# Language-model tower on one core: the order of the work around block 1, the place of one tanh, and the loading of the projection weights

## The chip, the cores and the metric

One core of a Trainium2 chip runs the whole program. The metric is the device time of one execution in microseconds (us); the time given for a kernel is the median of several runs. Inside the core TensorE (PE in the rows) multiplies, VectorE (DVE), ScalarE (ACT) and GpSimd (POOL) do the elementwise work, SyncE (SP) issues most loads and stores. GpSimd issues the gathers.

## The reference

8192 tokens (32 x 256 ids below 128) go through three stages, all in float32, with d = 512:

```
t  = rmsnorm(rmsnorm(emb[id]) * norm_weight @ proj_weight.T)
xi, gate = split(layernorm(t) @ w_in.T)              # 2 x 1024 channels
c  = causal depthwise conv(xi, 4 taps) + conv_b
h1 = t + (silu(c) * D * silu(gate)) @ w_out.T
a  = gelu(round(layernorm(h1) @ W1.T / 0.1) * 0.1)   # 2048 channels
out = h1 + a @ W2.T
```

The ids take only 128 values, so everything up to `xi` and `gate` is a table of 128 rows: one row for each id, four tap tables, one gate table, one token table.

## The kernel before, in words

**Tables.** The kernel first computes the 128-row tables. TensorE multiplies the scaled embedding with the projection (L997 to L1002), turns the centred result (L1006), and makes four 512-column halves of the table with `table(0)`, `table(2)`, `table(1)`, `table(3)` (L1008 to L1011), each of which waits for its quarter of w_in (`win_in`, L987). `keep_warm` runs matmuls on constants whose result nobody reads. VectorE makes the tap tables from them (`tap_table`, L727 to L731), then the one-hot columns (L850) on which TensorE's first look-ups wait (L1125).

**Blocks.** The tokens are 16 blocks (NB) of 512, each of four tiles (TT) of 128. For a block, TensorE does three phases: `mix` (four tiles, 24 matmuls each, L1027: the output projection), `ffn_up` (eight pairs of 16 matmuls, L1051) and `ffn_down` (four tiles of 32 matmuls, L1069). Its order is up(0), then for each n: mix(n), down(n-1), up(n) (L1156 to L1161). Operands are split in a high and a low float16 half, made by ScalarE and VectorE in turn. A mix tile t of 2 or more waits until VectorE has taken the tile two before it out of PSUM (`h1_done`, L1019). A pair p of 2 or more waits until ScalarE has quantised the pair two before it (`quant_done`, L1047).

**Orders by hand.** Every engine runs its list as it is written. Blocks 0 and 1 get their taps by one-hot look-ups on TensorE (`look_up`, `look_up_gate`); from block 2 on POOL gathers table rows from DRAM (`gather_z`, `gather_taps`, `gather_gate`) and VectorE adds the taps (`add_taps`, L789: three adds of 1.2 us in line). While block n is in mix and down, the other engines run `conv_and_norm(n)`: `layer_stats` (L810 to L815, takes the mix out of PSUM), `layer_norm` (L824) with the reciprocal root from POOL between them (`layer_rstd`, L450 and L452), `xn_lo`, and for block m = n + 1 the steps `add_taps`, `tanh` (ScalarE, L586), `silu` (L794), `gate` (L800), `h_lo` (L804). SP issues the transposes of both. While block n is in up, ScalarE runs `quantise` (L603) and two `gelu` halves (L608, L612) for each pair, VectorE `act_lo` (L834); the second gelu half of pair p waits for `act_lo` of pair p - 2 (L611). `add_taps(n + 2, 1)` stands behind `act_lo(n, 1)` (L960).

**Around block 0's mix.** VectorE's list at L868 to L898 alternates `part_lo` (low halves of the weights, 2.3 us each, L745), `looked_gate` (L769), `layer_stats`, `layer_norm` and `turned_lo` (L778). TensorE's list at L1133 to L1151 puts the turns of the normalised tiles (`turn_xn`, L978) between the mixes and the look-ups of block 1. `low_known` says whether the low halves of W1 and W2 are all zero; TensorE loads that flag (L1150) to choose its branch.

**Loads.** SP issues in order: emb_cols, norm_weight, proj_weight (1 MB), emb_table (L271 to L274), the quarters of w_in with the conv weights, bias and D between them (L289 to L295), the ids and the first weight quads.

Of the kernel before, what the change touches and what calls it, by code (L numbers as in the profile page):

```python
# [5 lines left out]
def lm_tower(nc, tap_ids, seq_ids, emb_table, emb_cols, norm_weight, proj_weight, w_in, w_out, conv_w, conv_b, skip_d, w1, w2, out):  # L6
# [13 lines left out]
    NB = TOK // BT  # L20
# [15 lines left out]
    with ctx:  # L36
# [101 lines left out]
        staged = [sem(f"staged{i}") for i in range(6)]  # L138
        proj_in = sem("proj_in")
        win_in = [sem(f"win_in{i}") for i in range(4)]  # L140
# [129 lines left out]
        def _(sp):  # L270
            sp.dma_start(cols_t, emb_cols).then_inc(cols_in, 16)  # L271
            sp.dma_start(nw, norm_weight).then_inc(out_slot_dma[1], 16)
            sp.dma_start(proj_t, proj_weight).then_inc(proj_in, 16)
            sp.dma_start(emb, emb_table).then_inc(out_slot_dma[0], 16)  # L274

# [75 lines left out]
        def _(pool):  # L351
# [112 lines left out]
            gather_taps(2, 1)  # L464
            gather_taps(2, 2)

            for n in range(1, NB):
                m = n + 1
                conv = m < NB
                more = m + 1 < NB  # L470
                if conv:
                    gather_gate(m, 1)
                layer_rstd(n, 0)
                if conv:
                    gather_z(m, 2)
                layer_rstd(n, 1)
                if conv:
                    gather_gate(m, 2)
                    gather_z(m, 3)
                layer_rstd(n, 2)  # L480
                if conv:
                    gather_taps(m, 3)
                layer_rstd(n, 3)
                if conv:
                    gather_gate(m, 3)
                if more:
                    gather_z(m + 1, 0)
                    gather_taps(m + 1, 0)
                    gather_gate(m + 1, 0)
                if more:  # L490
                    gather_z(m + 1, 1)
                    gather_taps(m + 1, 1)
                if conv:
                    for t in range(TT):
                        gather_residual(m, t)
                if more:
                    gather_taps(m + 1, 2)

        @block.scalar
        def _(act):  # L500
            act.wait_ge(consts_done, 3)
            nc.scalar.activation(low_sq[:, 0:1], minus_half[:, :], ACT.Gelu_apprx_tanh)
# [160 lines left out]

            def conv_and_norm(n, conv, more):
                m = n + 1
# [13 lines left out]
                if conv:  # L679
                    tanh(m, 3)  # L680
                    h_hi(m, 3)
                if more:
                    tanh(m + 1, 0)

            def activate(n):
                for p in range(NP):
                    quantise(n, p)
                    gelu(n, p)

            conv_and_norm(1, True, True)  # L690
            activate(1)
            with act.Fori(0, NB - 4) as b:
                conv_and_norm(b + 2, True, True)
                activate(b + 2)
            conv_and_norm(NB - 2, True, False)
            activate(NB - 2)
            conv_and_norm(NB - 1, False, False)
            activate(NB - 1)

        @block.vector  # L700
        def _(dve):
# [169 lines left out]
            looked_silu(1, 1)  # L871
            part_lo(2)
            looked_gate(1, 1)
            layer_stats(0, 0, 0)
            part_lo(3)
            layer_norm(0, 0, 0)
            layer_stats(0, 0, 1)
# [32 lines left out]

            add_taps(2, 1)

            def conv_and_norm(n, slot_b, slot_n, conv, more):
                b, m = n - 1, n + 1
                if conv:
                    silu(m, 0)
                    gate(m, 0)
                layer_stats(n, slot_n, 0)
                if conv:
                    silu(m, 1)  # L920
                    h_lo(m, 0)
                layer_stats(n, slot_n, 1)
                layer_norm(n, slot_n, 0)
# [38 lines left out]

            with dve.Fori(0, NB - 3) as b:
                slot_b = dve.snap((b % 2) * TT)
                slot_n = dve.snap(((b + 1) % 2) * TT)
                conv_and_norm(b + 1, slot_b, slot_n, True, True)
                activations(b + 1, True)
            for n in (NB - 2, NB - 1):
# [6 lines left out]
        def _(pe):  # L975
# [20 lines left out]
            pe.wait_ge(consts_done, 1)  # L996
            keep_warm(16)  # L997
            pe.wait_ge(proj_in, 16)
            pe.wait_ge(cols_scaled, KD)
            for k in range(KD):  # L1000
                mm = nc.tensor.matmul(py[0], cols_nw[:, k, :], proj_t[:, k, :], start=(k == 0), stop=(k == KD - 1))
            mm.then_inc(proj_done, 1)  # L1002
# [140 lines left out]
            turn_xn(2)  # L1143
            look_up(1, 3)
            pe.wait_ge(low_squared, LOW_QUADS)
            pe.wait_ge(h1_done, TT - 1)
            nc.tensor.matmul(pm[0][0:1, 0:LOW_QUADS], ones[:, :], low_sq[:, :], start=True, stop=True).then_inc(low_reduced, 1)
            turn_xn(3)
            pe.wait_ge(low_known, 1)
            no_low = pe.value_load(low_flag[0:1, 0:1], min_val=0, max_val=1)  # L1150
            look_up_gate(1, 3)  # L1151

# [69 lines left out]
```

## Time and profile before

| | us |
|---|---|
| median of 3 runs | 1298.32 (1298.31 to 1303.06) |
| the profiled execution, its own time | 1297.6 |
| its span, first to last instruction | 1295.8 |
| TensorE busy | 1280.8 (99% of the span) |
| VectorE, ScalarE, POOL busy | 830.3, 603.4, 493.9 |
| mean granted TensorE clock | 0.999 of full speed |

The span is 1.8 us shorter than the profiled execution's own time, and that is 0.7 us under the median. The mean clock is 0.999 over the whole span, so a fall of the clock can only have been short.

### The profile page before, as it was taken

What the parts mean: (1) busy time and instruction counts of PE and PEld (TensorE: products, weight loads), DVE (VectorE), ACT (ScalarE), POOL (GpSimd) and SP (SyncE); (2) the same over time, 40 slices, a digit from 0 to 9 for tenths busy, and PEclk for the clock granted to TensorE, in tenths of its full rate; (3) what the DMA queues carried; (4) which work ended last, traced back from release to release, by engine and by line L of the source; (5) the groups of instructions that cost most, each with busy time, mean ns of one, the idle gap of its engine ahead of it and who ended that gap; (6) DMA issues with size and microseconds to landing.
All of it is one profiled execution on the core that took longest, in us unless ns stands there. A gap on an engine that the chain in (4) does not pass through costs nothing.

```text
span 1295.8 us, 15928 instructions
## 1 busy us (share of the span) xinstructions
PE 1280.8 (99%) x5879; PEld 578.8 (45%) x5879; DVE 830.3 (64%) x920; ACT 603.4 (47%) x622; POOL 493.9 (38%) x500
## 2 busy tenths in 40 slices
PE   8999899999999999999999999999999999999998
PEld 3444344444444444444444444444444444444444
DVE  4887957667585666758666675866657586663321
ACT  3878254362725427272543727345272634527061
POOL 1132653435455244544524353452525444240100
PEclk9999999999999999999999999999999999999999
DMA  9733994949779495977949597694949869580200
GB/s 375 304 114 128 256 265 114 274 149 244 206 195 269 112 236 188 241 216 180 283 106 254 172 235 227 170 284 110 268 154 243 228 166 247 146 219 0 49 16 34
DMA packets 242414, 248.75 MB, mean 192 GB/s; under 512 B 190675, under 2 KB 190803, under 8 KB 240342
## 3 DMA queue, kind: packets, MB, share of 16 engines
q0 software_dynamic: 45440, 163.60, 41.1%
q1 hardware_dynamic: 196950, 84.85, 29.3%
q8 instruction: 12, 0.20, 0.1%
q14 instruction: 12, 0.10, 0.0%
HBM read 183.63 MB, written 19.67 MB: 157 GB/s over the span
## 4 chain that ended last, share of the span: by engine, by line
PE 89%; DMA 3%; DVE 3%; ACT 2%; issue 1%; POOL 1%; SPq 1%; DVEq 0%; ACTq 0%
PE py L1069 32%; PE pf L1051 32%; PE pm L1027 24%; DMA w1t<-in_L_attn_w_in_dram 1%; DMA h_t<-th 1%; PE pf L1087 1%; ACT a_t L603 1%; ACT act L612 1%; ACT a_t L608 0%; DVE zbuf L789 0%; DVE zbuf L764 0%; ACT h_t L568 0%; SPq L330 0%; DVE zbuf L769 0%; PE pm L989 0%
## 5 line engine op out<-in xcount | busy, mean ns | idle before, releaser
L1051 PE MATMUL pf<-xn_t,w1t 128*128 128x512 f16 x2048 | 444.8, 379 | 0.1
L1069 PE MATMUL py<-w2t,a_t 128*128 128x512 f16 x2048 | 444.6, 379 | 0.0
L1027 PE MATMUL pm<-wot,h_t 128*128 128x512 f16 x1536 | 336.5, 380 | 3.4 <-DVE h L810 3.4
L834 DVE TENSOR_TENSOR a_t<-act,a_t 128x1024 f16<-128x1024 f32 x128 | 156.3, 1224 | 238.2 <-ACT act L612 238.1
L1051 PEld LDWEIGHTS pf<-xn_t,w1t 128*128 128x128 f16 x2048 | 200.3, 98 | 242.0 <-ACT a_t L603 0.8
L1069 PEld LDWEIGHTS py<-w2t,a_t 128*128 128x128 f16 x2048 | 200.4, 98 | 241.6
L789 DVE TENSOR_TENSOR zbuf<-zbuf,tapbuf 128x1024 f32<-128x1024 f32 x168 | 205.5, 1223 | 70.6 <-DMA tapbuf<-tap_rows,ids 66.2
L400 POOL DMA_INDIRECT tapbuf<-tap_rows,ids x168 | 201.8, 1201 | 93.5 <-DVE zbuf L789 51.0
L1027 PEld LDWEIGHTS pm<-wot,h_t 128*128 128x128 f16 x1536 | 150.6, 98 | 185.9 <-DVE h L810 3.9
L586 ACT ACTIVATE th<-zbuf 128x1024 f32<-128x1024 f32 x56 | 59.0, 1053 | 247.8 <-DVE zbuf L789 138.3
L603 ACT ACTIVATE a_t<-pf 128x1024 int16<-128x1024 f32 x128 | 130.6, 1020 | 87.5 <-PE pf L1051 87.4
L400 POOL DMA_INDIRECT gbuf<-gate_rows,ids x56 | 56.0, 1000 | 240.0 <-DVE zbuf L800 232.5
L400 POOL DMA_INDIRECT zbuf<-tap_rows,ids x56 | 63.9, 1142 | 218.6 <-DVE th L804 209.2
L608 ACT ACTIVATE a_t<-a_t 128x1024 f16<-128x1024 int16 x128 | 135.4, 1058 | 4.1
L612 ACT ACTIVATE act<-a_t 128x1024 f32<-128x1024 int16 x128 | 133.3, 1041 | 0.0
L590 ACT ACTIVATE th<-zbuf 128x1024 f16<-128x1024 f32 x56 | 59.2, 1057 | 134.5 <-DVE zbuf L800 134.5
L596 ACT ACTIVATE act<-act 128x512 f16<-128x512 f32 x60 | 37.8, 630 | 156.7 <-DVE act L824 127.8
L400 POOL DMA_INDIRECT resid<-tok_rows,ids x64 | 76.8, 1199 | 42.5 <-DMA ids<-in_x_dram 23.5
L840 DVE SCALAR_TENSOR_TENSOR out_sb<-py,h 128x512 f32<-128x512 f32 x64 | 43.5, 684 | 60.3 <-PE py L1069 47.4
L794 DVE SCALAR_TENSOR_TENSOR zbuf<-th,zbuf 128x1024 f32<-128x1024 f32 x56 | 68.7, 1227 | 13.1 <-ACT th L586 13.1
L800 DVE TENSOR_TENSOR zbuf<-gbuf,zbuf 128x1024 f32<-128x1024 f32 x56 | 68.5, 1223 | 4.4
L804 DVE TENSOR_TENSOR th<-zbuf,th 128x1024 f16<-128x1024 f32 x56 | 68.1, 1217 | 1.1 <-ACT th L590 1.1
(123 smaller groups left out, 513.1 us busy)
## 6 DMA issues: line engine op xcount, KB each, us to landing
out_dram<-out_sb SPq DMA_DIRECT2D x64, 256.0 KB, 5.6
a_t<-in_L_ffn_W_dram SPq DMA_DIRECT2D x6, 1024.0 KB, 7.1
w1t<-in_L_attn_w_in_dram SPq DMA_DIRECT2D x4, 1024.0 KB, 16.4
tapbuf<-tap_rows,ids POOLq DMA_INDIRECT x168, 6.1
h<-in_L_attn_conv_w_dram SPq DMA_DIRECT2D x1, 2048.0 KB, 12.9
a_t<-in_L_attn_w_out_dram SPq DMA_DIRECT2D x2, 1024.0 KB, 24.4
tap_rows<-w2t SPq DMA_DIRECT2D x4, 512.0 KB, 12.1
xn_t<-act SPq DMA_TRANSPOSE x120, 4.2
```

Source lines behind the costliest of these rows:

```text
L400: nc.gpsimd.indirect_dma_start(out=dst, out_offset=None, in_=table, in_offset=bass.IndirectOffsetOnAxis(ap=ids[:, lag, g:g + 1], axis=0)). ...
L603: nc.scalar.activation(quant(p), pf[p % 2][:, :, :], ACT.Copy, scale=QUANT / (S_XN * S_W)).then_inc(quant_done, 1)
L608: nc.scalar.activation(a_t[:, 0, 2 * p:2 * p + 2, :], quant(p), ACT.Gelu_apprx_tanh, scale=1.0 / QUANT).then_inc(gelu_done, 1)
L612: nc.scalar.activation(act32[:, p % 2, :, :], quant(p), ACT.Gelu_apprx_tanh, scale=1.0 / QUANT).then_inc(gelu_done, 1)
L789: nc.vector.tensor_tensor(zt, zt, tapbuf[:, j - 1, :], ALU.add).then_inc(tap_added, 1)
L794: nc.vector.scalar_tensor_tensor(zt, th[:, t % 2, :], 1.0, zt, ALU.add, ALU.mult).then_inc(u_done, 1)
L800: nc.vector.tensor_tensor(zt, gbuf[:, :], zt, ALU.mult).then_inc(h_done, 1)
L804: nc.vector.tensor_tensor(hh[:, t % 2, 1, :], zbuf[:, t % 2, :], hh[:, t % 2, 0, :], ALU.subtract).then_inc(h_lo_done, 1)
L834: nc.vector.tensor_tensor(a_t[:, 1, 2 * p:2 * p + 2, :], act32[:, p % 2, :, :], a_t[:, 0, 2 * p:2 * p + 2, :], ALU.subtract).then_inc(a_lo ...
L1027: mm = nc.tensor.matmul(pm[t % 2][:, :], h_t[:, s, k, t * P:(t + 1) * P], wot[:, w, k, :], start=(k == 0 and s == w), stop=(k == KI - 1 an ...
L1051: mm = nc.tensor.matmul(pf[p % 2][:, j, :], w1t[:, w, k, cols], xn_t[:, s, k, :], start=(k == 0 and w == s), stop=(k == KD - 1 and (w, s) ...
L1069: mm = nc.tensor.matmul(py[t % 2][:, :], a_t[:, s, k, tile], w2t[:, w, k, :], start=(k == 0 and s == w), stop=(k == KF - 1 and (s, w) == p ...
```

## The change

Five edits, none of which changes what is computed.

1. Start. proj_weight is loaded in four quarters with a semaphore each, and TensorE multiplies quarter k once it and the k-th scaled column block are there. norm_weight and emb_table are issued from ScalarE's queue, ahead of its first wait. The first `keep_warm` has 12 matmuls for 16.
2. Block 0, VectorE: `layer_stats(0, 0, 0)` goes ahead of `looked_gate(1, 1)`, and `layer_norm(0, 0, 0)` ahead of `part_lo(3)`.
3. Block 0, TensorE: the one-row reduction for the flag goes ahead of `look_up(1, 3)`, and the load of the flag ahead of `turn_xn(3)`.
4. Block 1: VectorE's `add_taps(2, 1)` moves from ahead of `conv_and_norm(1)` into it, behind both `layer_stats`; the first `layer_stats` goes to the front. On POOL `gather_taps(2, 2)` moves behind `layer_rstd(1, 1)` and ahead of `gather_z(2, 2)`. VectorE's block 1 is written out ahead of its loop, which has one turn less.
5. All blocks 1 to 13: ScalarE's `tanh(n + 2, 0)` moves from the end of `conv_and_norm(n)` to behind `gelu(n, 3)` in the up phase.

```diff
@@ sync
-            sp.dma_start(nw, norm_weight).then_inc(out_slot_dma[1], 16)
-            sp.dma_start(proj_t, proj_weight).then_inc(proj_in, 16)
-            sp.dma_start(emb, emb_table).then_inc(out_slot_dma[0], 16)
+            for k in range(KD):
+                sp.dma_start(proj_t[:, k, :], proj_weight[:, k, :]).then_inc(proj_in[k], 16)
@@ gpsimd
             gather_taps(2, 1)
-            gather_taps(2, 2)
...
+                if n == 1:
+                    layer_rstd(n, 0)
                     gather_gate(m, 1)
-                layer_rstd(n, 0)
-                if conv:
+                    layer_rstd(n, 1)
+                    gather_taps(m, 2)
                     gather_z(m, 2)
-                layer_rstd(n, 1)
+                else:
...
@@ scalar
+            act.dma_start(nw, norm_weight).then_inc(out_slot_dma[1], 16)
+            act.dma_start(emb, emb_table).then_inc(out_slot_dma[0], 16)
             act.wait_ge(consts_done, 3)
...
                     tanh(m, 3)
                     h_hi(m, 3)
-                if more:
-                    tanh(m + 1, 0)
...
+            def activate(n, more):
                 for p in range(NP):
                     quantise(n, p)
                     gelu(n, p)
+                    if more and p == 3:
+                        tanh(n + 2, 0)
@@ vector
             part_lo(2)
+            layer_stats(0, 0, 0)
             looked_gate(1, 1)
-            layer_stats(0, 0, 0)
+            layer_norm(0, 0, 0)
             part_lo(3)
-            layer_norm(0, 0, 0)
             layer_stats(0, 0, 1)
...
-            add_taps(2, 1)
-
             def conv_and_norm(n, slot_b, slot_n, conv, more):
                 b, m = n - 1, n + 1
-                if conv:
+                if isinstance(n, int) and n == 1:
+
+                    layer_stats(n, slot_n, 0)
                     silu(m, 0)
                     gate(m, 0)
-                layer_stats(n, slot_n, 0)
-                if conv:
+                    layer_stats(n, slot_n, 1)
+                    add_taps(m, 1)
+                    h_lo(m, 0)
                     silu(m, 1)
-                    h_lo(m, 0)
-                layer_stats(n, slot_n, 1)
+                else:
...
@@ tensor
-            keep_warm(16)
-            pe.wait_ge(proj_in, 16)
-            pe.wait_ge(cols_scaled, KD)
+            keep_warm(12)
             for k in range(KD):
+                pe.wait_ge(proj_in[k], 16)
+                pe.wait_ge(cols_scaled, k + 1)
                 mm = nc.tensor.matmul(py[0], cols_nw[:, k, :], proj_t[:, k, :], start=(k == 0), stop=(k == KD - 1))
...
             turn_xn(2)
-            look_up(1, 3)
             pe.wait_ge(low_squared, LOW_QUADS)
             pe.wait_ge(h1_done, TT - 1)
             nc.tensor.matmul(pm[0][0:1, 0:LOW_QUADS], ones[:, :], low_sq[:, :], start=True, stop=True).then_inc(low_reduced, 1)
-            turn_xn(3)
+            look_up(1, 3)
             pe.wait_ge(low_known, 1)
             no_low = pe.value_load(low_flag[0:1, 0:1], min_val=0, max_val=1)
+            turn_xn(3)
             look_up_gate(1, 3)
```

## Rows read from the trace of the kernel before

**Rows 1.** The page, part 1: busy time of TensorE.

```profile
PE 1280.8 (99%) x5879; PEld 578.8 (45%) x5879; DVE 830.3 (64%) x920; ACT 603.4 (47%) x622; POOL 493.9 (38%) x500
```

**Rows 2.** What TensorE waited for, whole run: total us, times, longest.

```profile
PE pm L1027 <- DVE h L810: 3.4, 1, 3.4
...
PE pm L1113 <- issue: 0.9, 1, 0.9
```

**Rows 3.** TensorE in order of time, first 32 us: start, duration, operation, idle before.

```profile
7.89 3.70 PE L1001 MATMUL py<-h_t,act 128*128 128x512 f32 x8 [1.67 <-DMA h_t<-n_L_tok_proj_weight_dram]
...
18.58 3.67 PE L989 MATMUL py<-w1t,resid 128*128 128x512 f32 x8
23.11 3.70 PE L989 MATMUL pm<-w1t,resid 128*128 128x512 f32 x8 [0.86 <-DMA w1t<-in_L_attn_w_in_dram]
```

**Rows 4.** VectorE in order of time: the second tap table.

```profile
26.96 2.07 DVE L727 SCALAR_TENSOR_TENSOR w2t<-pm,scalars,h 128x512 f32<-128x512 f32 x3 [1.06 <-PE pm L989]
```

**Rows 5.** Busy time of the engines, clock and DMA by microsecond, 3 to 4.

```profile
3.00:4.00 1.00, 1.00 (x4) 0.44 (x3) 0.44 (x3) 0.00 (x0) 0.05 (x1) 1.00 0.55 156
```

**Rows 6.** All engines in order of time, 62 to 70 us.

```profile
62.53 5.34 PE L1027 MATMUL pm<-wot,h_t 128*128 128x512 f16 x24
...
64.62 0.68 DVE L810 SCALAR_TENSOR_TENSOR h<-pm,resid 128x512 f32<-128x512 f32 x1
...
66.28 2.26 DVE L745 SCALAR_TENSOR_TENSOR w1t<-a_t,w1t 128x2048 f16<-128x2048 f32 x1
66.45 2.14 POOL L450 TENSOR_TENSOR veps<-mv,eps_ln 128x1 f32<-128x1 f32 x1 [19.61 <-DVE mv L815]
68.67 0.57 POOL L452 TENSOR_TENSOR rstd<-veps,minus_half 128x1 f32<-128x1 f32 x1
69.27 0.55 DVE L824 TENSOR_SCALAR act<-h,mv,rstd 128x512 f32<-128x512 f32 x1 [0.73 <-POOL rstd L452]
...
69.88 0.66 PE L978 MATMUL py<-ident,act 128*128 128x128 f32 x4 [2.00 <-DVE act L824]
```

**Rows 7.** VectorE and POOL side by side, 42 to 43 us.

```profile
42.60 1.23 DVE L769 TENSOR_TENSOR zbuf<-py,zbuf 128x1024 f32<-128x1024 f32 x1
...
42.74 0.95 POOL L400 DMA_INDIRECT resid<-tok_rows,ids  x1 [0.31 <-issue]
```

**Rows 8.** All engines in order of time, 89 to 90 us.

```profile
89.62 0.66 PE L978 MATMUL pf<-ident,act 128*128 128x128 f32 x4
...
89.98 0.14 DVE L893 TENSOR_SCALAR low_flag<-low_sum 1x1 int32<-1x1 f32 x1
```

**Rows 9.** TensorE in order of time, up phase of block 0 to block 1.

```profile
92.04 27.79 PE L1051 MATMUL pf<-xn_t,w1t 128*128 128x512 f16 x128
119.67 10.52 PE L1027 MATMUL pm<-wot,h_t 128*128 128x512 f16 x48
133.57 12.22 PE L1027 MATMUL pm<-wot,h_t 128*128 128x512 f16 x48 [3.38 <-DVE h L810]
```

**Rows 10.** VectorE in order of time, 126 to 133 us.

```profile
126.58 3.88 DVE L789 TENSOR_TENSOR zbuf<-zbuf,tapbuf 128x1024 f32<-128x1024 f32 x3
...
132.83 0.68 DVE L810 SCALAR_TENSOR_TENSOR h<-pm,resid 128x512 f32 x1
```

**Rows 11.** Busy time, granted clock and DMA, 134 to 137 us.

```profile
134.00:137.00 3.00, 3.00 (x9) 1.04 (x8) 2.50 (x4) 0.95 (x2) 0.88 (x3) 0.50 0.91 264
```

**Rows 12.** POOL at 137.63 us, then VectorE at 186.20 us, both from the order of time.

```profile
137.63 1.00 POOL L400 DMA_INDIRECT zbuf<-tap_rows,ids  x1 [2.13 <-DVE th L804]
...
186.20 3.76 DVE L789 TENSOR_TENSOR zbuf<-zbuf,tapbuf 128x1024 f32<-128x1024 f32 x3 [1.53 <-DMA tapbuf<-tap_rows,ids]
```

**Rows 13.** The page, part 5: ScalarE's steps of an up phase, and TensorE's weight loads.

```profile
L1051 PEld LDWEIGHTS pf<-xn_t,w1t 128*128 128x128 f16 x2048 | 200.3, 98 | 242.0 <-ACT a_t L603 0.8
...
L603 ACT ACTIVATE a_t<-pf 128x1024 int16<-128x1024 f32 x128 | 130.6, 1020 | 87.5 <-PE pf L1051 87.4
...
L612 ACT ACTIVATE act<-a_t 128x1024 f32<-128x1024 int16 x128 | 133.3, 1041 | 0.0
```

More of the change, by code:

```diff
@@ L138, in lm_tower @@
         staged = [sem(f"staged{i}") for i in range(6)]
-        proj_in = sem("proj_in")
+        proj_in = [sem(f"proj_in{k}") for k in range(KD)]
         win_in = [sem(f"win_in{i}") for i in range(4)]
@@ L470, in _ @@
                 more = m + 1 < NB
-                if conv:
+                if n == 1:
+                    layer_rstd(n, 0)
                     gather_gate(m, 1)
-                layer_rstd(n, 0)
-                if conv:
+                    layer_rstd(n, 1)
+                    gather_taps(m, 2)
                     gather_z(m, 2)
-                layer_rstd(n, 1)
+                else:
+                    if conv:
+                        gather_gate(m, 1)
+                    layer_rstd(n, 0)
+                    if conv:
+                        gather_z(m, 2)
+                    layer_rstd(n, 1)
                 if conv:
@@ L662, in _, with conv_and_norm @@
                     tanh(2, 0)
-            def conv_and_norm(n, conv, more):
+            def conv_and_norm(n, conv):
                 m = n + 1
@@ L681, in conv_and_norm @@
                     h_hi(m, 3)
-                if more:
-                    tanh(m + 1, 0)
-            def activate(n):
+            def activate(n, more):
                 for p in range(NP):
@@ L688, in activate @@
                     gelu(n, p)
-            conv_and_norm(1, True, True)
-            activate(1)
+                    if more and p == 3:
+                        tanh(n + 2, 0)
+            conv_and_norm(1, True)
+            activate(1, True)
             with act.Fori(0, NB - 4) as b:
[L693 to L698, printed above, removed]
+                conv_and_norm(b + 2, True)
+                activate(b + 2, True)
+            conv_and_norm(NB - 2, True)
+            activate(NB - 2, False)
+            conv_and_norm(NB - 1, False)
+            activate(NB - 1, False)
         @block.vector
@@ L909, in _ @@
                     add_taps(2, 0)
-            add_taps(2, 1)
             def conv_and_norm(n, slot_b, slot_n, conv, more):
                 b, m = n - 1, n + 1
-                if conv:
+                if isinstance(n, int) and n == 1:
+                    layer_stats(n, slot_n, 0)
                     silu(m, 0)
                     gate(m, 0)
-                layer_stats(n, slot_n, 0)
-                if conv:
+                    layer_stats(n, slot_n, 1)
+                    add_taps(m, 1)
+                    h_lo(m, 0)
                     silu(m, 1)
-                    h_lo(m, 0)
-                layer_stats(n, slot_n, 1)
+                else:
+                    if conv:
+                        silu(m, 0)
+                        gate(m, 0)
+                    layer_stats(n, slot_n, 0)
+                    if conv:
+                        silu(m, 1)
+                        h_lo(m, 0)
+                    layer_stats(n, slot_n, 1)
                 layer_norm(n, slot_n, 0)
@@ L961, in activations @@
                         add_taps(n + 2, 1)
[L963 to L967, printed above, removed]
+            conv_and_norm(1, 0, TT, True, True)
+            activations(1, True)
+            with dve.Fori(0, NB - 4) as b:
+                slot_b = dve.snap(((b + 1) % 2) * TT)
+                slot_n = dve.snap((b % 2) * TT)
+                conv_and_norm(b + 2, slot_b, slot_n, True, True)
+                activations(b + 2, True)
             for n in (NB - 2, NB - 1):
```

## Prediction

> **What bounds the kernel now.** First the page's busy times: TensorE is busy for 99% of the span [rows 1], so almost nothing but an idle stretch of TensorE, or a stretch at a low clock, can be won. Then the list of what TensorE waited for: one wait of 3.4 us in the mix of block 1, 0.9 us ahead of a gate look-up behind the flag load [rows 2]; the order of time adds 2.0 us at the first turn [rows 6] and some waits in the table stage [rows 3]. All of that lies in the first 140 us, and together it is what the sum below works on. After it a matmul is issued every 0.216 us (128 take 27.63 us from start to start [rows 9]). The reader is to see that each gain in time for TensorE is also time taken from the engines that feed it.
>
> **Part 1, the start.** The projection began at 7.89 after 1.67 us of waiting for one 1 MB load, and ran 3.70 [rows 3], so it ended at 11.6. In quarters TensorE works while the rest lands. The last quarter lands about when the whole did (the same bytes, with emb_table beside them from the other queue), at 7.5 to 8, and one quarter of the 3.70 us, 0.93, follows: done by 9, 2.6 us sooner. The turn and table(0) go with it, but not the rest: table(2) began at 18.58, table(1) at 23.11 after a wait for its w_in quarter, and VectorE's second tap table waited for that [rows 3, 4]. The third table is bound by the bytes ahead of it in the load queue, and they stay the same. What can be won is the hole in that queue: from 3 to 4 us the DMA engines were busy to 0.55 [rows 5], since the small norm_weight load kept the projection's issue back. With it gone the whole queue is earlier by up to 0.45 us, and with it table(1), the tap table and the look-ups. I take 0.4; the bounds are 0.5 and, if the extra issue on SP (four for three, all later ones 0.4 us late) shows, -0.2. The two issues that ScalarE now makes stand before work that waited several us for its data; the four fewer warming matmuls end before the data is there. Both cost nothing.
>
> The Trainium skill (DMA: Bandwidth & Descriptors, Issuing engines are not separate DMA queues) says that loads issued from several engines run on the same 16 DMA engines and save only the time of issue. By that rule the part is worth no more than the issue that goes; it speaks against any larger gain.
>
> **Part 2, the first turn.** TensorE would have been free at 62.53 + 24 x 0.216 = 67.71; it turned at 69.88, when the layer norm (69.27, 0.55 us) was done. Before that stood part_lo(3) from 66.28, under which POOL's first small step took 2.14 us (ended 68.59), and 0.57 us of the root [rows 6]. Now layer_stats(0, 0, 0), which began at 64.62 and let part_lo(3) in at 66.28, starts where looked_gate did, 1.2 us earlier, and ends at 65.1; looked_gate fills VectorE until 66.4. Does POOL stall under looked_gate as under part_lo? looked_gate reads one operand from PSUM, and in an earlier such step a gather issue of POOL took its usual 0.95 us [rows 7]. So the root is there at 66.1, the norm at 67.0, and the turn starts at 67.71: 2.17 us sooner, with 0.7 to spare. Even with POOL blocked until 66.4 the norm would come at 67.7.
>
> **Part 3, the flag.** turn(3) stood at 89.62, the flag was made at 89.98 + 0.14 = 90.12, and the gate look-up began 0.9 us after the turn's end, at 91.18: the load costs 1.06 us after the flag [rows 2, 8]. With the new order look_up(1, 3) covers it in part. But VectorE doesn't gain the full 2.17 us: it is busy without a gap with part_lo(4), (5), (6) and the norms between, and I get its last layer norm 1.6 to 1.7 us earlier, the flag at 86.9, turn(3) at 88.0 (TensorE free at 87.5). From turn(3) to the up phase it was 2.42 us [rows 8, 9] (turn, ScalarE's copy, VectorE's subtraction), and that chain is what bounds the start; 0.2 of it goes, since looked_gate(1, 2) is out of the way sooner. So parts 2 and 3 together are worth 1.8 us, not 2.17 + 0.9. Bounds: 1.3 (POOL blocked after all) and 2.2.
>
> **Part 4, block 1.** mix(1, 2) began 3.38 us late, at 133.57, because layer_stats(1, 0) came at 132.83, behind add_taps(2, 1) (126.58, 3.88 us), silu and gate [rows 9, 10]. The granted clock was then 0.50, its lower level of 1.2 GHz, for some 3 us after it [rows 11], and the 48 matmuls took 12.22 us where the 48 before took 10.52 [rows 9]: 1.70 more. Now layer_stats comes at 126.6, ahead of the need at 130.0, and the second at 130.8, ahead of 135.2. From issue to issue the gap was 133.57 - 130.04 = 3.53. Gain: 3.53 + 1.70 = 5.2 us.
>
> Then what is late next. VectorE still has the same work for block 2 in front of it, and TensorE is 5.2 us nearer. In times of this trace the up phase of block 1 now starts at 119.67 + 224 x 0.216 = 168.0 and its last pair at 192.2. That pair waits for quantise(1, 5). In ScalarE's list that stands behind the second gelu half of pair 4, which waits for act_lo(1, 2), and that stands in VectorE behind add_taps(3, 1), which ran from 186.20 to 189.96, after waiting for its gather [rows 12]. Add an elementwise step of 1.2 [rows 7], a gelu of 1.04 and a quantise of 1.02 [rows 13]: 193.3, so a new wait of 1.1 us even if VectorE is no later. And it may be later: gather_z(2, 2), issued at 137.63 [rows 12], now stands behind three gathers that wait for add_taps(2, 1), which start at 132.4. POOL's roots for tile 1 run under them, 2 to 2.7 us [rows 6], and three gather issues of 1.3 to 1.9 follow: about 139.7, so add_taps(2, 2) comes some 1.3 us late. The new wait lies between 0 (the DMAs catch up) and 4.5 us; I take 1.7, the middle of 1.1 and 1.1 + 1.3.
>
> The Trainium skill has a rule against this order (SBUF — State Buffer, SBUF: two separate sides): a VectorE step with two SBUF inputs and a GpSimd step that reads SBUF exclude each other for a whole instruction. The 2.14 us above agree with it. By it POOL's roots for block 1 now run under silu, gate and add_taps, and the gathers queued behind them slip; were that 2 us at add_taps(3, 1) and not 1.3 at most, the sum would come out 1.3 us higher.
>
> **Part 5, tanh.** It is a step of the same shape as quantise and gelu, some 1.05 us, and a pair of 16 x 0.216 = 3.45 us leaves ScalarE 0.3 us beside its three steps [rows 13]. So pair 4 is quantised 0.75 us late; but TensorE asks for a quantise only when the next pair is done too, 3.45 - 1.0 = 2.4 us after its end, so nobody waits. What it gives: all weight loads of the up phases waited 0.8 us for quantise [rows 13], in blocks whose tanh was held by a late transpose. I take 0.2. It also is what keeps the first quantise of block 1 on time now.
>
> **Sum:** 0.4 + 1.8 + 5.2 - 1.7 + 0.2 = 5.9 us off the profiled 1297.6, 1291.7; the median lies 0.7 above that execution, so 1292.4 us. This kernel's measurement can tell about 0.5% (6.5 us) from no change; the forecast is just short of that.
>
> **The rivals.**
> - No wait in up(1): the gathers land sooner since VectorE's waits ahead of them were for DMAs. Then 1.7 comes back: 1290.7. For it: what VectorE waited for ahead of add_taps(3, 1) was a gather [rows 12], not its own list, and the DMAs have no more to move than before. Against: most of what that gather queues behind is issued by VectorE's progress, which is no earlier. Chance 0.21.
> - A long wait in up(1), or for the transposes ahead of it: 4 us for 1.7, and as after the 3.38 us wait the clock falls for another 1.7. Then 1292.4 + 2.3 + 1.7 = 1296.4. It decides once add_taps(3, 1) ends about 2.5 us later than it did. Chance 0.12.
> - The clock falls at the start. table(0) ended just ahead of 18.58 and now ends at 15.9; table(2)'s weights were there by 18.58 [rows 3] and may land as late as 18.1 now: up to 2.2 us idle, and another 0.9 before table(1). The trace has no fall after 2.00 us idle, and one after 3.38 [rows 6, 9, 11]. It would cost 1.6 us of which the wait for table(1) absorbs 0.9: 1293.1. Chance 0.13. The Trainium skill (TensorE: Matmul & The Clock Gate, Loop structure matters more than you think) warns of just this, a long wait for a DMA between matmuls.
> - Slower: tanh in the up phase. If ScalarE's spare time is not enough in blocks 1 to 13, each pays the full 1.06: 13 x 1.06 = 13.8, so 1306.2. It decides where act_lo or the tanh's own inputs are over 2 us late at pair 4. Against it: those inputs were in time when tanh stood ahead of the up phase, and now have four pairs, 13.8 us, more. Chance 0.04.
>
> **How the numbers follow.** The forecast case has 0.50. Faster by over 0.5% means under 1291.8: all of the first rival and a good third of the forecast case, 0.40. Slower by over 0.5% is the tanh case, 0.03. The rest, 0.57, is within. The range goes from all gains at their upper bound, 1290.0, to near the long wait, 1296.0.
>
> **What would show it.** The 3.38 us wait and the 0.50 clock near 134 are gone; the first turn starts with the end of mix(0, 1); the up phase of block 0 starts near 89.8; table(2) and table(1) wait for w_in; in up(1) TensorE waits for ScalarE's L603, 1 to 2.5 us, ahead of its last pair. I am wrong if that wait is missing or over 3 us, if the clock falls in the tables, or if later blocks take other than 352 x 0.216 = 76.0 us.

## The result, and the profile after

The changed kernel took **1306.88 us** (median of six runs, 1304.53 to 1309.95), the kernel before beside it 1298.65 (six runs, 1296.49 to 1303.06): a ratio of 1.0044, 95% interval 1.0024 to 1.0064. I had said 1292.4, 1290.0 to 1296.0. It is slower, and outside the range. The profiled execution took 1305.93, its span is 1304.0 with a mean clock of 0.995; the execution of before took 1297.6, so what its trace shows is a loss of 8.3 us.

The page, part 1, and the longest of what TensorE waited for over the whole run (total, times, longest), kernel after:

```profile
PE 1283.2 (98%) x5875; PEld 579.5 (44%) x5875; DVE 830.3 (64%) x920; ACT 601.2 (46%) x622; POOL 490.6 (38%) x500
```

```profile
PE py L1086 <- DVE out_sb L847: 12.9, 2, 6.7
```

The 3.4 us wait in the mix and the 0.9 at the gate look-up [rows 2] are gone. A line that before did not have at all takes their place: `ffn_down` (L1086) waits twice for `finish` (L847), the VectorE step that reads a finished down tile out of PSUM and adds h1. A down tile of 2 or more can't start until `finish` has emptied the buffer of the tile two before it. TensorE in order of time, kernel after (start, duration, operation, idle before):

```profile
6.40 3.79 PE L1018 MATMUL py<-h_t,act 128*128 128x512 f32 x8
...
18.39 3.67 PE L1006 MATMUL py<-w1t,resid 128*128 128x512 f32 x8 [1.30 <-DMA w1t<-in_L_attn_w_in_dram]
...
30.29 1.04 PE L1104 MATMUL pf<-xn_t,tapbuf 128*128 128x512 f16 x4 [0.76 <-DVE onehot L857]
...
66.67 0.60 PE L995 MATMUL py<-ident,act 128*128 128x128 f32 x4
...
88.50 27.80 PE L1068 MATMUL pf<-xn_t,w1t 128*128 128x512 f16 x128 [0.55 <-DVE xn_t L785]
116.14 20.88 PE L1044 MATMUL pm<-wot,h_t 128*128 128x512 f16 x96
136.86 13.98 PE L1086 MATMUL py<-w2t,a_t 128*128 128x512 f16 x64
157.58 8.44 PE L1086 MATMUL py<-w2t,a_t 128*128 128x512 f16 x32 [6.74 <-DVE out_sb L847]
172.21 9.64 PE L1086 MATMUL py<-w2t,a_t 128*128 128x512 f16 x32 [6.19 <-DVE out_sb L847]
181.69 27.79 PE L1068 MATMUL pf<-xn_t,w1t 128*128 128x512 f16 x128
```

The same stretch of before, for three rows that [rows 9] does not have:

```profile
31.33 1.04 PE L1087 MATMUL pf<-xn_t,tapbuf 128*128 128x512 f16 x4 [0.76 <-DVE onehot L850]
...
145.63 27.79 PE L1069 MATMUL py<-w2t,a_t 128*128 128x512 f16 x128
173.25 27.79 PE L1051 MATMUL pf<-xn_t,w1t 128*128 128x512 f16 x128
```

Subtracting start from start gives the whole account. The first look-ups come 1.04 us sooner, up(0) 3.54 (92.04 in [rows 9]), down(0) 8.77. Then down(0) takes 181.69 - 136.86 = 44.83 us for 27.62, 17.21 more, and up(1) starts 8.44 late. From there to the end of the span it is 1122.31 us after and 1122.55 before. So **all of the loss is two waits in one phase**, ahead of the last two tiles of down(0), and the low clock behind them (the granted clock is the third number from the end):

```profile
156.00:158.00 2.00, 0.42 (x2) 0.15 (x3) 1.52 (x2) 0.00 (x0) 0.81 (x1) 0.50 1.18 283
158.00:160.00 2.00, 2.00 (x6) 0.74 (x5) 0.00 (x0) 0.00 (x0) 0.13 (x1) 0.50 0.90 156
...
172.00:176.00 4.00, 3.79 (x9) 1.34 (x10) 2.62 (x3) 1.36 (x2) 1.78 (x3) 0.50 1.02 224
```

Why `finish` was late shows in VectorE's order of time, kernel after:

```profile
145.13 3.88 DVE L796 TENSOR_TENSOR zbuf<-zbuf,tapbuf 128x1024 f32<-128x1024 f32 x3 [4.46 <-DMA zbuf<-tap_rows,ids]
...
156.84 0.68 DVE L847 SCALAR_TENSOR_TENSOR out_sb<-py,h 128x512 f32<-128x512 f32 x1
167.06 0.69 DVE L836 SCALAR_TENSOR_TENSOR act<-act 128x512 f16<-128x512 f32 x1 [9.54 <-ACT act L603]
167.67 3.88 DVE L796 TENSOR_TENSOR zbuf<-zbuf,tapbuf 128x1024 f32<-128x1024 f32 x3
171.47 0.68 DVE L847 SCALAR_TENSOR_TENSOR out_sb<-py,h 128x512 f32<-128x512 f32 x1
```

and in ScalarE's, the step that VectorE waited 9.54 us for:

```profile
166.40 0.63 ACT L603 ACTIVATE act<-act 128x512 f16<-128x512 f32 x1 [10.74 <-DMA xn_t<-act]
```

`finish(0, 0)` stands behind add_taps(2, 2), which waited 4.46 us for the gather of z; `finish(0, 1)` behind xn_lo(1, 3), behind a step of ScalarE that waited 10.74 us for a transpose to release its buffer (2.38 before). The two finishes of before:

```profile
156.52 0.68 DVE L840 SCALAR_TENSOR_TENSOR out_sb<-py,h 128x512 f32<-128x512 f32 x1
...
161.94 0.68 DVE L840 SCALAR_TENSOR_TENSOR out_sb<-py,h 128x512 f32<-128x512 f32 x1
```

TensorE's need for the first was at 145.63 + 13.8 = 159.4 then, and is at 136.86 + 13.8 = 150.7 now. So the two waits differ in kind. `finish(0, 0)` comes 0.3 us later than before, and the need 8.8 us sooner; `finish(0, 1)` comes 9.5 us later.

The time from issue to landing of transposes of xn in the stretch 126 to 172 us, the view by tile, before and then after. The view has a landing for only some of the eight, four of before and two of after (6.2 and 12.0), so ScalarE's wait for the buffer is the firmer number:

```profile
DMA to landing us min/median/max: 3.9/5.1/7.4
```

```profile
DMA to landing us min/median/max: 6.2/9.1/12.0
```

And what POOL had issued just ahead of them (kernel after): the three tap gathers that the change moved here, and the gather of z behind them.

```profile
131.98 1.58 POOL L399 DMA_INDIRECT tapbuf<-tap_rows,ids  x1 [0.18 <-issue]
133.87 1.99 POOL L399 DMA_INDIRECT tapbuf<-tap_rows,ids  x1 [0.31 <-issue]
136.16 1.29 POOL L399 DMA_INDIRECT tapbuf<-tap_rows,ids  x1 [0.30 <-issue]
137.75 0.94 POOL L399 DMA_INDIRECT zbuf<-tap_rows,ids  x1 [0.30 <-issue]
```

That gave two theories. **A, demand:** TensorE asks 8.8 us sooner and VectorE's list is no faster, so a wait was due whatever the DMAs do. **B, collision:** the moved gathers share the DMA engines with the transposes of h(2) and xn(1) and with the gather of z behind them, and these land late. A third, from the prediction, was that another of the five parts costs more than thought.

### The profile page after: what moved, and what is told of

The parts are those of the page before. It is cut to its first block, busy times and chain, and to the rows that moved or that the text cites. A ratio compares the mean times of both kernels' runs of the same rounds, so it can differ in the third digit from the quotient of the medians.

```text
span 1304.0 us, 15899 instructions
## 1 busy us (share of the span) xinstructions
PE 1283.2 (98%) x5875; PEld 579.5 (44%) x5875; DVE 830.3 (64%) x920; ACT 601.2 (46%) x622; POOL 490.6 (38%) x500
## 4 chain that ended last, share of the span: by engine, by line
PE 92%; DMA 3%; ACT 2%; DVE 2%; issue 1%; SPq 0%; DVEq 0%; ACTq 0%
PE py L1086 33%; PE pf L1068 32%; PE pm L1044 24%; PE pf L1104 2%; DMA xn_t<-act 2%; DMA w1t<-in_L_attn_w_in_dram 1%; DVE zbuf L796 1%; ACT act L619 1%; ACT a_t L610 1%; ACT a_t L615 0%; PE py L1130 0%; DVEq L819 0%; PE pm L1006 0%; PE py L1006 0%; ACT h_t L575 0%
## 5 line engine op out<-in xcount | busy, mean ns | idle before, releaser
L1086 PE MATMUL py<-w2t,a_t 128*128 128x512 f16 x2048 | 448.9, 381 | 12.9 <-DVE out_sb L847 12.9
L1086 PEld LDWEIGHTS py<-w2t,a_t 128*128 128x128 f16 x2048 | 201.3, 98 | 257.9 <-DVE out_sb L847 13.9
L399 POOL DMA_INDIRECT tapbuf<-tap_rows,ids x168 | 196.5, 1170 | 95.7 <-DVE zbuf L796 53.2
L399 POOL DMA_INDIRECT resid<-tok_rows,ids x64 | 81.1, 1267 | 43.9 <-DMA ids<-in_x_dram 24.8
L847 DVE SCALAR_TENSOR_TENSOR out_sb<-py,h 128x512 f32<-128x512 f32 x64 | 43.3, 684 | 54.6 <-PE py L1086 47.2
```

What stands on the lines that cost most here:

```text
L399: nc.gpsimd.indirect_dma_start(out=dst, out_offset=None, in_=table, in_offset=bass.IndirectOffsetOnAxis(ap=ids[:, lag, g:g + 1], axis=0)). ...
L1086: mm = nc.tensor.matmul(py[t % 2][:, :], a_t[:, s, k, tile], w2t[:, w, k, :], start=(k == 0 and s == w), stop=(k == KF - 1 and (s, w) == p ...
```

## The experiments

Every ratio is to the kernel before, in runs on the same chip. The median of before was 1300.4 to 1300.6 there.

**1. Block 1 undone.** After, with the orders of block 1 on VectorE and POOL put back; the other four parts stay.

```diff
             gather_taps(2, 1)
+            gather_taps(2, 2)
...
-                    layer_rstd(n, 1)
-                    gather_taps(m, 2)
...
+            add_taps(2, 1)
...
-                    layer_stats(n, slot_n, 1)
-                    add_taps(m, 1)
```

> The changed kernel with block 1 in the old order on VectorE and GpSimd; start, first turn, flag and tanh stay changed. Both theories of the loss (the moved gathers slow the transposes; or TensorE simply asks for py sooner) put it into block 1: about 1295 us, 3.7 under before, with the up phase of block 0 still starting near 88.5 us and the 3.4 us wait at mix(1, 2) back. If the early gains themselves cause the lateness in down(0), the waits there stay and it is 1300 us or more.

1294.54 (1292.46 to 1303.27), ratio 0.9959 (0.994 to 0.9977). The loss is in block 1's orders alone; what is left is a small gain. The profiled execution was its slowest, 1303.27, and shows why one execution isn't enough to read this kernel (TensorE in order of time):

```profile
129.83 12.22 PE L1030 MATMUL pm<-wot,h_t 128*128 128x512 f16 x48 [3.40 <-DVE h L811]
...
170.23 9.10 PE L1072 MATMUL py<-w2t,a_t 128*128 128x512 f16 x32 [7.46 <-DVE out_sb L841]
```

The 3.4 us of the old order are back, and a wait of 7.46 for `finish(0, 1)` besides. ScalarE had waited 13.09 us for the transposes of xn there, so the old order can meet late transposes too. The median lies 8.7 us under this execution, so most of its executions seem not to; only this one has a trace.

**2. Block 1 alone.** Before, with only part 4.

```diff
-            gather_taps(2, 2)
...
+                    layer_rstd(n, 1)
+                    gather_taps(m, 2)
+                    gather_z(m, 2)
...
-            add_taps(2, 1)
...
+                    layer_stats(n, slot_n, 1)
+                    add_taps(m, 1)
```

> The kernel before with the new order of block 1 alone. Both theories: slower than before by 17.2 - 5.2 = 12 us (about 1310), with the two waits of some 6.5 us at down(0, 2) and down(0, 3). If the moved tanh or the flag order is needed for the loss, it is under 6 us slower.

1308.52 (1304.36 to 1316.93), ratio 1.0064 (1.004 to 1.0088). Part 4 needs no help from the others. Its profiled execution, 1316.93, has both waits longer, and a third:

```profile
PE py L1085 <- DVE out_sb L846: 16.7, 2, 8.7
PE pf L1067 <- ACT a_t L609: 2.5, 1, 2.5
```

**3. Thin gathers.** After, but the three moved gathers fetch 16 of 128 partitions. The other rows of that tile keep old taps, so this kernel leaves out a part of the computation; instructions, orders and waits are the same.

```diff
-                    rows(tapbuf[:, j - 1, :], tap_rows[j], j, g, tap_in[j - 1])
+                    if g == FIRST + 2:
+                        nc.gpsimd.indirect_dma_start(out=tapbuf[0:16, j - 1, :], out_offset=None, in_=tap_rows[j],
+                                                     in_offset=bass.IndirectOffsetOnAxis(ap=ids[0:16, j, g:g + 1], axis=0)).then_inc(tap_in[j - 1], 16)
+                    else:
+                        rows(tapbuf[:, j - 1, :], tap_rows[j], j, g, tap_in[j - 1])
```

> The changed kernel, but the three moved gathers (taps of block 2, tile 2) fetch 16 of 128 partitions, so an eighth of the bytes; the other rows of that tile keep old taps, that part of the computation is left out. Theory collision: the transposes from 138 us on land in 4 to 7 us again and not in 12 to 14.5, the wait at down(0, 2) shrinks from 6.7 to about 3 us, that at down(0, 3) to under 1, total about 1294. Theory demand (finish stands too late in the list, whatever the DMAs do): both waits stay near 6 us, total about 1306.

1294.46 (1293.77 to 1296.36), ratio 0.9949 (0.9934 to 0.9964): 12.4 us off, with nothing changed but how much three gathers fetch. (Their issue on POOL gets shorter by that too, 3.2 us in all for 4.9.) The total and both waits are where theory B had them; one transpose took 10.3 us, over the 7 that it allowed. The landing of xn's transposes in the same stretch, then TensorE:

```profile
DMA to landing us min/median/max: 4.2/4.8/10.3
```

```profile
137.87 13.98 PE L1090 MATMUL py<-w2t,a_t 128*128 128x512 f16 x64
155.45 8.57 PE L1090 MATMUL py<-w2t,a_t 128*128 128x512 f16 x32 [3.60 <-DVE out_sb L851]
164.68 7.08 PE L1090 MATMUL py<-w2t,a_t 128*128 128x512 f16 x32 [0.66 <-DVE out_sb L851]
171.60 27.79 PE L1072 MATMUL pf<-xn_t,w1t 128*128 128x512 f16 x128
```

and VectorE's add_taps(2, 2), which had waited 4.46 us:

```profile
142.54 3.89 DVE L800 TENSOR_TENSOR zbuf<-zbuf,tapbuf 128x1024 f32<-128x1024 f32 x3 [1.05 <-DMA zbuf<-tap_rows,ids]
```

ScalarE's wait for xn's buffer is 5.79 us for 10.74. This splits the 17.21 us. down(0) takes 171.60 - 137.87 = 33.73 here, 6.1 over 27.62: a wait of 3.60 with its low clock and one of 0.66 are there without the load of the three gathers, and that is theory A. The other 11.1 us go with the load, theory B: the second wait through the transposes, the first through the gather of z, which had queued behind the three.

The split hangs on the yardstick. Against VectorE's times of before, the first wait with its low clock (8.4 of the 17.2 us) is demand, as `finish(0, 0)` was no later than it had been, and only the second (8.8 us) is late transposes. With thin gathers VectorE came sooner than it ever had. Either way both theories hold, A for 6 to 8 us and B for 9 to 11.

**4. The demand met.** After, with VectorE's `finish(0, 0)` ahead of layer_stats(1, 3), and `finish(0, 1)` where `finish(0, 0)` was, in block 1 only.

```diff
                     add_taps(m, 2)
+                if first:
+                    finish(b, slot_b, 0)
                 layer_stats(n, slot_n, 3)
...
-                finish(b, slot_b, 0)
+                if first:
+                    finish(b, slot_b, 1)
+                else:
+                    finish(b, slot_b, 0)
                 xn_lo(n, 3)
                 if conv:
                     add_taps(m, 3)
-                finish(b, slot_b, 1)
+                if not first:
+                    finish(b, slot_b, 1)
```

> The changed kernel with finish(0, 0) ahead of layer_stats(1, 3) and finish(0, 1) in its place, in block 1 only. Theory demand: the two waits at down go and nothing takes their place, about 1290. Theory collision: the waits at down go or shrink under 2 us, but the transposes are as late as before, so up(1) waits 5 to 9 us for xn_turned, about 1299 to 1301.

1310.28 (1297.67 to 1312.79), ratio 1.0074 (1.0051 to 1.0097). Slower than both expectations had it. The profiled execution is the one at 1297.67: no wait in down(0), three of 3.85 in all for quantise in up(1), and ScalarE waited 1.67 us for xn's buffer. It can't explain the median. So I took one more execution of it.

> finish_early once more, for its trace: its profiled execution (1297.7 us) was 12.6 us under the median of its runs. Collision theory: the slower executions have transposes of 12 us and more between 138 and 165 us and a wait of TensorE for xn_turned or for quantise in up(1) of 8 us or more; if not, the 12 us lie in other blocks.

1309.71, and its list of TensorE's waits is that of the median:

```profile
PE pf L1075 <- DMA xn_t<-act: 7.8, 1, 7.8
PE pf L1075 <- ACT a_t L610: 7.6, 3, 5.7
...
PE py L1093 <- DVE out_sb L847: 1.1, 1, 1.1
```

With `finish` in time, down(0) hardly waits, and the same late transposes hit directly: up(1) waits 7.8 us for xn itself. Their landing in this execution was 6.5/14.6/15.6 us (min/median/max), in the one at 1297.67 it was 4.4/5.7/8.4, and ScalarE waited 12.17 us. The two executions are of one kernel and 12 us apart: theory B again, and it also shows that the moved gathers don't collide in every execution. Moving only the consumer moves only the place of the wait. Nor is 1290 reached without the collision, as the waits for quantise in up(1) come up.

**5. The gathers out of the transposes' way.** The kernel of 4, with `gather_taps(2, 2)` back in its old place, straight behind `gather_taps(2, 1)` and ahead of both roots. For that its buffer must be free, so add_taps(2, 1) comes second in VectorE's list, not fourth.

```diff
+            gather_taps(2, 2)
...
                     layer_rstd(n, 1)
-                    gather_taps(m, 2)
                     gather_z(m, 2)
...
                     layer_stats(n, slot_n, 0)
+                    add_taps(m, 1)
                     silu(m, 0)
                     gate(m, 0)
                     layer_stats(n, slot_n, 1)
-                    add_taps(m, 1)
```

> The changed kernel with block 1 in a third order: layer_stats(1, 0), then add_taps(2, 1), silu(2, 0), gate(2, 0), layer_stats(1, 1); gather_taps(2, 2) back ahead of the other gathers on GpSimd, so that it moves its bytes before the first transposes; finish(0, 0) and finish(0, 1) early as in the run before. Theory collision: transposes land in 4 to 7 us, no wait in mix(1) and none in down(0), up(1) starts near 164.5 with 1 to 3 us of waiting for quantise in it; 1290 to 1292 us. If early demand alone is the cause (TensorE 8.8 us ahead of the rest, wherever the gathers stand), waits of over 5 us turn up in up(1) and the time is 1297 or more.

1300.91 (1296.77 to 1304.71), ratio 0.9993 (0.9969 to 1.0017). No wait is left in mix(1) or down(0), and xn's transposes land in 3.2/5.9/6.7 us. ScalarE waits 4.42 us for xn's buffer, for 10.74. So the collision is mostly gone in this stretch, but the time isn't the 1290 to 1292 that I expected of that: a wait of over 5 us in up(1) and a time of over 1297 are what I had put down for early demand. It is the wait that the prediction had named (TensorE in order of time):

```profile
184.18 3.63 PE L1075 MATMUL pf<-xn_t,w1t 128*128 128x512 f16 x16 [1.71 <-ACT a_t L610]
188.07 3.63 PE L1075 MATMUL pf<-xn_t,w1t 128*128 128x512 f16 x16 [0.26 <-ACT a_t L610]
197.52 6.33 PE L1075 MATMUL pf<-xn_t,w1t 128*128 128x512 f16 x16 [5.82 <-ACT a_t L610]
```

add_taps(3, 1) waited 7.18 us for its gather and ended at 194.3, for 189.96 in [rows 12].

**6. The late taps behind more of the up phase.** The kernel of 5, with add_taps(3, 1) behind act_lo(1, 3) for act_lo(1, 1).

```diff
-                    if more and p == 1:
+                    if more and p == (3 if isinstance(n, int) and n == 1 else 1):
                         add_taps(n + 2, 1)
```

> taps_first, with add_taps(3, 1) in the up phase of block 1 behind act_lo(1, 3) and not act_lo(1, 1). If the waits for quantise in up(1) come from add_taps(3, 1) waiting for its gather in front of act_lo, as the prediction worked out, they are gone: 1 to 3 us faster than taps_first, 1289 to 1290. If they come from ScalarE's own list (tanh behind gelu(1, 3)), nothing changes.

1294.63 (1292.37 to 1296.04), ratio 0.9948 (0.9926 to 0.997). That is 6.3 us off, more than the 1 to 3 I expected, and still some 5 above where I expected it. The last two waits go; the first grows from 1.71 to 4.39 us, and VectorE's list says what it is:

```profile
186.43 13.08 PE L1075 MATMUL pf<-xn_t,w1t 128*128 128x512 f16 x48 [4.39 <-ACT a_t L610]
```

```profile
179.68 1.23 DVE L796 TENSOR_TENSOR zbuf<-zbuf,tapbuf 128x1024 f32<-128x1024 f32 x1 [7.09 <-DMA tapbuf<-tap_rows,ids]
```

add_taps(3, 0), ahead of act_lo(1, 0), waits 7.09 us for its gather.

**7. add_taps(3, 0) too.** Behind act_lo(1, 1), and add_taps(3, 1) behind act_lo(1, 4).

```diff
-                if more:
+                if more and not first:
                     add_taps(m + 1, 0)
...
-                    if more and p == (3 if isinstance(n, int) and n == 1 else 1):
-                        add_taps(n + 2, 1)
+                    if isinstance(n, int) and n == 1:
+                        if p in (1, 4):
+                            add_taps(n + 2, p // 4)
+                    elif more and p == 1:
+                        add_taps(n + 2, 1)
```

> The third order of block 1 (taps_first_late31), with add_taps(3, 0) moved out of conv_and_norm(1) to behind act_lo(1, 1), and add_taps(3, 1) behind act_lo(1, 4). The wait of 4.4 us in up(1) stood behind an add_taps(3, 0) that waited 7.1 us for its gather in front of act_lo(1, 0). If that order on VectorE is what is left of the loss, the waits in up(1) fall under 1.5 us in total and the time is 1290 to 1292. If the collision of transposes and gathers moves to wherever VectorE is, another wait of 3 us or more appears and it is no faster than taps_first_late31.

1295.10 (1294.34 to 1297.01), ratio 0.9952 (0.9935 to 0.9969): no better, and one wait of 5.03 us for quantise remains. It isn't the gather any more: that took 15.1 us, but add_taps(3, 0), now at 186.49, didn't wait for it. What act_lo(1, 0) stood behind is the last `finish` of block 0, and that waited for an output store to release its buffer:

```profile
183.61 0.69 DVE L847 SCALAR_TENSOR_TENSOR out_sb<-py,h 128x512 f32<-128x512 f32 x1 [12.37 <-DMA out_dram<-out_sb]
```

SP had issued that store at 166.2, and it landed after 17.3 us, beside three tap gathers, transposes of h(2) and the gathers of gate and z. So the second of the two expectations came true: the slow landings were met again at the next place that needs a transfer.

**8. The small parts, each alone on the kernel before.** Their diffs are those of the change (part 1; parts 2 and 3; part 5).

> The kernel before with the new start alone (quarters, small loads from ScalarE, 12 warming matmuls). Look-ups from 30.3 us in place of 31.3, all later work of TensorE 1.0 us earlier: 0.9992 of before. A fall of the clock in the table stage would show as a granted clock of 0.5 near 18 us and cost 0.7 us; the trace of the changed kernel shows none, so none is expected.

1299.55 (1296.69 to 1306.98), ratio 0.9998 (0.9981 to 1.0016). The clock doesn't fall in the tables. The profiled execution, 1306.98, met late transposes in the old order (ScalarE waited 11.00 us for xn's buffer):

```profile
170.67 8.57 PE L1070 MATMUL py<-w2t,a_t 128*128 128x512 f16 x32 [4.79 <-DVE out_sb L841]
```

Its gate look-up, ahead of all that, begins at 90.73 for 91.18: 0.45 sooner.

> The kernel before with the new order around the first turn and the flag alone. up(0) starts 2.0 to 2.5 us earlier (89.5 to 90.0), nothing else moves: 0.998 of before. If the denser start makes the transposes of block 1 collide with gathers, the gain is lost again in down(0).

1298.32 (1296.66 to 1300.73), ratio 0.9986 (0.997 to 1.0002). up(0) begins at 89.26, 2.78 sooner than in [rows 9]; the old wait in the mix is untouched, and what it costs has changed:

```profile
130.82 13.26 PE L1027 MATMUL pm<-wot,h_t 128*128 128x512 f16 x48 [3.39 <-DVE h L810]
143.92 27.79 PE L1069 MATMUL py<-w2t,a_t 128*128 128x512 f16 x128
```

> The kernel before with tanh(n + 2, 0) behind gelu(n, 3) in blocks 1 to 13 alone. Theory: the waits of TensorE for quantise in later up phases (0.3 to 2.6 us in the traces that have the old place) go, and nothing waits for the tanh; 0.2 to 1 us faster on the median. Rival of the prediction: each block pays up to 1.06 us, 13.8 us slower.

1298.59 (1295.91 to 1302.63), ratio 0.9985 (0.9971 to 1.0), hardly clear of noise. The weight loads of the up phases waited 0.3 us for quantise in its trace, for the 0.8 in [rows 13].

## Why the prediction was wrong, and where it was right

**The failed step is the first one of "Then what is late next" in part 4.** From "VectorE still has the same work for block 2 in front of it, and TensorE is 5.2 us nearer", which is right, I went to the last pair of up(1) and costed the wait for quantise there. In between lies down(0), whose tiles 2 and 3 wait for `finish` of tiles 0 and 1 (L1060 in the kernel before, and VectorE's list puts both behind add_taps). I never set those two against TensorE's need. The trace of before had all that was wanted. `finish(0, 0)` ended at 157.2 and TensorE needed it at 159.4: a slack of 2.2 us against a gain of 5.2 from this part, 8.8 with the others. Unless VectorE came sooner, the wait was 157.2 - 150.7 = 6.5 us, and with the low clock behind it the gain was gone. In the changed kernel it was 6.74. Experiment 3 measured this demand at 6.1 us in all, low clock included, with the gathers' load taken away.

**The second miss is a price I didn't put in.** I costed the three moved gathers on POOL (139.7 for the end of their issue; it was 137.5) and for the step that waits for them (1.3 us late; add_taps(2, 2) came 0.5 late), not for the transposes with which they now share the DMA engines. This is 9 to 11 us of down(0) here (experiment 3). In the forecast case it was put at nothing without a reason. With the missed demand it makes part 4 alone a loss of 8 us, 1308.5 against 1300.5 (experiment 2). The rival "a long wait in up(1), or for the transposes ahead of it" was of this kind, but had 4 us for its price where the two waits are 12.9, and 0.12 for its chance. The rival on the slower side, tanh at 1306.2, gave nearly the measured time by luck, by a mechanism that isn't there: after up(1) the run is 0.24 us shorter than before.

**The wait for quantise in up(1)**, the forecast's own term of 1.7 us: in the changed kernel it doesn't show, as up(1) starts 8.4 us late and everything is there. Once `finish` is in time it does: 5.82 us at the last pair in experiment 5, where I had bounded it at 4.5. The mechanism (act_lo behind an add_taps that waits for its gather) is as written; experiment 6, which moves only add_taps(3, 1), takes 6.3 us off the median. In experiment 5 add_taps(3, 1) ends 4.3 us later than before, over the 2.5 at which the rival of a long wait was to decide.

**Part 1** gave 1.04 us in the trace of after and 0.45 in its own, for 0.4 with bounds of -0.2 and 0.5; runs alone can't tell it from nothing. The projection starts at 6.40 and in one piece. table(2) waits 1.30 and table(1) no more; the fall of the clock did not come. The upper bound was passed in one of the two traces: table(2)'s w_in was there at 18.39 in the one and at 19.01 in the other. What made that difference no run shows.

**Parts 2 and 3** gave 3.54 - 1.04 = 2.50 us in the trace of after, 2.78 alone, for 1.8 with bounds of 1.3 and 2.2. The first turn comes 69.88 - 66.67 = 3.21 sooner, 2.17 beyond the start's gain, as worked out, and POOL's two steps took 0.19 and 0.57 us under looked_gate, so POOL wasn't blocked. All of it reached up(0): the last layer norm came 87.59 - 84.60 = 2.99 sooner, 1.95 beyond the start's gain, where I had 1.6 to 1.7, and turn(3) directly behind the look-up, where I had a gap of 0.5.

**Part 4's own gain** was 5.24 us (119.67 to 145.63 before, 116.14 to 136.86 after), for 5.2.

**Part 5** is small, as said: 0.24 us behind up(1) for 0.2, and 0.15% alone, with an interval that reaches no change. No block pays for the tanh.

Without part 4 the forecast's terms come to 2.4 us; experiment 1 measured 0.41% (0.23 to 0.6), 5.3 us. The terms as measured in the traces (3.54 and 0.24) are 3.8, inside that interval. The best versions here leave part 4's gain in and its cost out: experiment 6 at 0.9948 (0.9926 to 0.997). That is no clear step beyond experiment 1 at 0.9959, since their intervals overlap.

**What stays open.** Why the transposes sometimes land late in kernels where no gather was moved (experiments 1 and 8), and which of the executions get it, no run here tells. Experiment 4's two executions, both with the moved gathers, fall on either side in the same way. Nor do the runs tell whether it is the bytes or the number of gathered rows: experiment 3 took both.

## What to carry to other kernels

When a wait goes, walk TensorE's next phase tile by tile and set every signal that it waits for (the one that frees a PSUM buffer, not only the one that brings data) against its old time: the smallest slack is what the gain is cut to. A gather that moves in time is also a load on whatever transfer lies there; if a list behind it is held by short transposes, give it a place where none is in flight, and expect the next transfer in line (here a tap gather, then an output store) to be the next wait. And where the executions of a kernel spread by 1%, look at one near the median before naming a cause: the traces of experiments 1, 2, 4 (the first) and 8 (the start) were not.

## What the runs showed of the hardware

**Transposes beside gathers.** The transposes of xn whose landing the view has took 3.9 to 7.4 us before (four), 6.2 and 12.0 after (two), and a median of 14.6 in experiment 4's second execution. SP's issue of the last six took 12.43 us before, 20.83 after and 14.81 in experiment 3, from the first's start to the last's end. In that time the DMA engines were busy and moved little. Windows of 8 us, DMA share and GB/s last, kernel after and then before:

```profile
144.00:152.00 8.00, 6.84 (x32) 2.93 (x30) 6.19 (x8) 1.43 (x2) 4.66 (x5) 1.00 1.07 155
152.00:160.00 8.00, 2.42 (x6) 0.88 (x7) 5.35 (x7) 1.31 (x2) 2.52 (x3) 0.60 1.21 180
```

```profile
144.00:152.00 8.00, 8.00 (x39) 3.61 (x38) 7.75 (x10) 1.69 (x2) 6.14 (x6) 1.00 1.01 183
152.00:160.00 8.00, 8.00 (x39) 3.61 (x37) 6.67 (x9) 1.69 (x2) 4.29 (x6) 1.00 1.08 329
```

A full share at few GB/s is there before too; after, it fills both windows. The Trainium skill (DMA: Bandwidth & Descriptors, Queues, rings and completion order) says that each DMA engine goes round between the queue rows that have work, a packet at a time. The page of the profile has two queues that move nearly all, software_dynamic and hardware_dynamic; if POOL's gathers are the first and SP's transposes the second, each should be slowed by the other and none shut out. The landings fit in kind; how long a packet of either holds an engine, these runs don't show.

**The clock after a wait.** It fell to 0.50 (1.2 GHz) after TensorE's waits of 3.4 to 7.8 us in the traces above, and not after 1.30 at table(2) or 2.00 at the first turn. What it costs is not fixed: the 48 matmuls behind the same wait of 3.4 us took 12.06 us from start to start in [rows 9] and 13.10 in experiment 8 (parts 2 and 3), where full speed is 10.4. In experiment 5 the 16 behind the 5.82 us took 6.2 for 3.46.

**POOL under VectorE.** The two steps of a root took 1.10 and 1.64 us under add_taps(2, 1) (from 128.98 us) in the kernel after, 0.21 and 0.56 at 142 us, where VectorE was idle, and 0.19 and 0.57 at 64 us under looked_gate, which has one input in PSUM: the rule that the prediction weighed (SBUF — State Buffer, SBUF: two separate sides, of the Trainium skill) is borne out in kind, but the three gathers began at 131.98, so it cost the change little.
